# The first edge stage of a graph network: its rolled loop on three engines becomes straight-line code

## What was changed

The loop over iterations is gone: each of the three engines gets all 220 turns written out by the build, with integer turn numbers, so that addresses and wait values are constants. `wait_alone` puts its nop only behind a wait on a register's value; this helper is used by all stages, so waits on constants elsewhere (GpSimd's ahead of the gathers of both edge stages, and the peeled turns of other loops) lose their nop too. Loops of other stages stay loops. The plane's columns are marked in the same turns as before.

```diff
@@ -106,7 +106,8 @@
 def wait_alone(eng, sem, value):
 
     eng.wait_ge(sem, value)
-    eng.nop(nofuse=True)
+    if not isinstance(value, int):
+        eng.nop(nofuse=True)
 
 
 def spread(ap, *shape):
@@ -978,7 +979,7 @@
             return not isinstance(s, int) or s < G0_N
 
         def placing(i, q, odd):
-            return i is not None and not isinstance(i, int) and q % 2 == odd
+            return i is not None and 1 <= i < G0_N // RING and q % 2 == odd
 
         @block.sync
         def _(sp):
@@ -1005,12 +1006,7 @@
                     ).then_inc(s_rows[s % RING], 16)
 
         def turns(eng, step, tail=()):
-            for q in range(RING):
-                step(q, q, 0)
-            with eng.Fori(1, G0_N // RING) as i:
-                for q in range(RING):
-                    step(i * RING + q, q, i)
-            for s in range(G0_N // RING * RING, G0_N):
+            for s in range(G0_N):
                 step(s, s % RING, s // RING)
             for s in tail:
                 step(G0_N + s, (G0_N + s) % RING, None)
@@ -1095,21 +1091,16 @@
                     o.done(v.tensor_tensor(source[:], source[:], source3[:, :, n, :], ALU.subtract))
                     o.settle()
             dve.sem_inc(s_srck, 1)
-            peeled = o.n
 
             def step(s, q, i):
-                first, over = i is not None and isinstance(i, int), i is None
-                if first:
-                    o.n = peeled + 2 * s
-                elif not over and q == 0:
-                    o.enter(i - 1, 2 * RING)
-                if not (first and s < 1 or over and s > G0_N):
+                over = i is None
+                if not (s < 1 or s > G0_N):
                     weigh(s - 1, (q - 1) % RING)
                 if not over:
                     scores(s, q, i)
                     if before_end(s + AHEAD):
                         one_hot(s + AHEAD, (q + AHEAD) % RING)
-                    if first and s == AHEAD:
+                    if s == AHEAD:
                         places = Order(dve, s_place)
                         mine = slice(SCATTERS, SCATTERS + PLANE_EDGES)
                         number_tiles(places, tiles, k["iota"])
@@ -1117,10 +1108,8 @@
                         dve.sem_inc(s_digits, 1)
                     if placing(i, q, 0):
                         mark(column(i, q), q)
-                if not (first and s < 3):
+                if s >= 3:
                     accumulate(s - 3, (q - 3) % RING)
-                if not first and not over and q == RING - 1:
-                    o.leave(G0_N // RING - 1)
 
             turns(dve, step, range(3))
 
```

## The computation

```python
feats = jnp.einsum('nd,hdo->hno', x, Ws) + bs[:, None, :]
...
score = a_s[:, src] + a_d[:, dst] + aw_e[:, None] * elem[None, :] + ab[:, None]
w = jnp.exp(-jax.nn.relu(score / 20.0))
dst_f = feats[:, dst]
seg = lambda vals: jax.ops.segment_sum(vals, src, num_segments=N)
pooled = jax.vmap(lambda wi, fi: seg(wi[:, None] * fi))(w, dst_f)
row_sum = jax.vmap(lambda wi: seg(wi))(w)
out = pooled / row_sum[:, :, None]
```

## The kernel as it stood

| | |
|---|---|
| time, median of 3 | 2744.06 us (2740.74 to 2744.41) |
| profiled execution | 2744.94 us, span 2743.0 us |
| VectorE busy | 1949.9 us (71%), 6138 instructions |
| GpSimd busy | 1678.6 us (61%), 1693 instructions |
| TensorE matmuls busy | 1665.6 us (61%), 11708 |
| ScalarE busy | 1005.6 us (37%), 2718 |
| DMA queues of instructions | 93 packets, 1.03 MB |
| the stage's gathers | 440, from 628.9 to 1197.6 us of the span |

### Profiler output for the unedited kernel

The page is one execution under the profiler, slowest core; times in us unless marked ns, Lnnn a source line. Parts: engine busy times, 40 slices in busy tenths (PEclk is TensorE's granted clock), DMA queues, the critical chain, the costliest instruction groups (busy, mean ns, idle before and its releaser), DMA issues. The chain is left out here.

```text
span 2743.0 us, 52360 instructions
## 1 busy us (share of the span) xinstructions
PE 1665.6 (61%) x11708; PEld 1232.9 (45%) x11709; DVE 1949.9 (71%) x6138; ACT 1005.6 (37%) x2718; POOL 1678.6 (61%) x1693
## 2 busy tenths in 40 slices
PE   0036675714666666635599946856666666430798
PEld 0013343503444444424199944535545555430577
DVE  8988887307988888884544437768888888878424
ACT  0012222302555555531533315524444444431431
POOL 3547777775777777730677777257777777741100
PEclk9998886966999999875899978966666666655799
DMA  8000000006333333311534442133333333725201
GB/s 233 2 5 15 13 13 10 2 2 210 103 103 106 106 105 106 106 52 34 208 98 105 104 125 71 35 88 105 103 104 103 104 105 103 149 66 147 74 10 38
DMA packets 169037, 230.93 MB, mean 84 GB/s; under 512 B 72072, under 2 KB 127060, under 8 KB 168819
## 3 DMA queue, kind: packets, MB, share of 16 engines
q0 software_dynamic: 69328, 139.28, 19.0%
q1 hardware_dynamic: 99616, 90.61, 11.8%
HBM read 190.39 MB, written 39.38 MB: 84 GB/s over the span
## 5 line engine op out<-in xcount | busy, mean ns | idle before, releaser
L2337 POOL DMA_INDIRECT e_rows<-mid_table,rec x488 | 492.3, 1009 | 211.0 <-issue 134.1
L255 POOL DMA_INDIRECT mid_sorted<-p_record,p_row x391 | 409.8, 1048 | 206.1 <-issue 121.0
L1002 POOL DMA_INDIRECT e_rows<-mid_table,e_rec x440 | 427.2, 971 | 150.8 <-issue 101.2
L255 POOL DMA_INDIRECT mid_sorted<-keep_record,keep_row x231 | 225.6, 977 | 85.3 <-issue 69.6
L1188 PE MATMUL e_ps_A<-e_rows,e_hot 128*125 128x260 f32 x880 | 271.4, 435 | 3.5 <-DVE e_rows L1044 3.5
L2603 ACT ACTIVATE room<-room 128x66 f32 x488 | 125.0, 256 | 210.5 <-ACT room L2603 205.9
L1173 PE MATMUL e_ps_T<-e_identb,e_hot 128*125 128x128 bf16 x440 | 78.4, 265 | 179.6 <-DVE e_hot L1025 178.7
L1634 DVE TENSOR_SCALAR x_hT<-x_ps_h,keep_b1T 128x128 f32<-128x128 f32 x256 | 72.2, 345 | 160.1 <-PE x_ps_y L1673 139.5
L2675 PE MATMUL e_ps_mT<-keep_ident,room 128*128 128x128 f32 x488 | 114.2, 412 | 108.3 <-DVE room L2361 108.3
L1188 PEld LDWEIGHTS e_ps_A<-e_rows,e_hot 128*125 128x125 f32 x880 | 166.4, 211 | 22.8 <-DVE e_rows L1044 4.4
L1044 DVE TENSOR_TENSOR e_rows<-e_rows 128x512 f32<-128x512 f32 x220 | 150.8, 685 | 2.5 <-ACT e_rows L1146 1.4
(11 more groups left out here) (609 smaller groups left out, 4456.3 us busy)
## 6 DMA issues: line engine op xcount, KB each, us to landing
mid_expert_in<-p_zrow SPq DMA_DIRECT2D x1, 8192.0 KB
w<-in_L_ffn_w SPq DMA_DIRECT2D x16, 512.0 KB
x_w<-in_L_ffn_w SPq DMA_DIRECT2D x16, 512.0 KB
x_y<-in_L_ffn_b SPq DMA_DIRECT2D x64, 128.0 KB
x_xs<-mid_expert_in SPq DMA_DIRECT2D x64, 128.0 KB
mid_expert_out<-x_y SPq DMA_DIRECT2D x64, 128.0 KB
f_w_all<-in_L_ffn_W SPq DMA_DIRECT2D x16, 512.0 KB
e_rows<-mid_table,rec POOLq DMA_INDIRECT x488
```

Source lines behind the costliest of these rows:

```text
L255: pool.indirect_dma_start(out=to, out_offset=bass.IndirectOffsetOnAxis(ap=row[:, t:t + 1].bitcast(U32), axis=0), in_=record[:, t, :], in_o ...
L1002: pool.indirect_dma_start(out=rows[:, s % RING * 2 + j, :], out_offset=None, in_=k["table"], in_offset=bass.IndirectOffsetOnAxis(ap=rec[:, ...
L2337: pool.indirect_dma_start(out=rows[:, j, q, :], out_offset=None, in_=k["table1"], in_offset=bass.IndirectOffsetOnAxis(ap=rec[:, i * TG + q ...
```

## On the chip

Change in run time: +0.95%.

The changed kernel takes 2769.6 us (median of 7 runs, 2766.28 to 2774.85) against 2743.74 us before (8 runs): ratio 1.0095, 95% interval 1.0084 to 1.0106. It is slower by 26 us, 0.9%; the forecast was 2740.6 us.

A forecast was written before the change was run, and what follows sets the result against it. GpSimd's gathers were taken to bound the stage; 2.5 us from stretched gathers, 0.5 us from the first turn's nops and 0.5 us from drain and peeled turns gave 2744.1 - 3.5 = 2740.6 us, range 2735 to 2747.

The forecast's parts named there:

- GpSimd sets the pace of the stage: In the changed stage, GpSimd's 440 gathers at 1.26 us from start to start set the turn, 2.51 us a pair.
- all of it shortens engines that wait for GpSimd: Dropped branches, register addresses and nops on VectorE, ScalarE and TensorE, two or three nops per turn each, shorten only waiting engines.
- The stretched gathers before the change: Gathers of 1.47 us against 0.95 in the stage; cause left open, a third counted as gain, 2.5 us.
- the 7.7 us: GpSimd's loss against its floor in the stage: 540.2 us taken, 532.5 us for 424 gathers at 1.256 us.
- one late release: A late release of GpSimd in the stage, counted with the stretched gathers in the 7.7 us.
- The other side: Three engines fetching some 200 fresh turns cost 0.5 us per eight turns, 13 us less 3.5: 2754 us; slower: 0.12.
- The nops: Gains of 0.5 us in the stall before the 17th gather, and 0.5 us in the drain and other stages' peeled turns.

## Looking back

### Why the prediction was wrong

The forecast was 2740.6 us, a gain of 3.5 us; measured were 2769.6 us, a loss of 26 us.

**What was right.** GpSimd sets the pace of the stage. A gather takes 0.953 us, the next one starts 0.30 us after it, and a pair costs 2.51 us, before and after; the 78 long gathers are on the path one for one. From the first gather to the last the stage went from 567.8 to 600.0 us; these 32 us are 440 times the rise of the mean gather from 971 to 1044 ns.

**The step that failed** was "all of it shortens engines that wait for GpSimd", taken to mean that it can't do harm. The support for it, VectorE's score step waiting 0.95 us for gathered rows, came from the end of the stage. Over the whole stage only 65 of the 220 score steps had waited for rows, 17.8 us in all, so VectorE's own timing set where its operations fell. Taking the register instructions off VectorE shortened its way from the score step to the multiply of the gathered rows, from 1.04 to 0.87 us (1.56 to 1.38 us in turns that also make marks), and a turn with marks from 2.68 to 2.47 us, now less than the 2.51 us of a pair. Afterwards 140 score steps waited, 107.6 us in all. Before, the score step behind a turn with marks came late, typically 0.55 us after a gather's start, and the multiply 0.2 to 0.4 us after the next gather's start. After, it came as soon as its rows had landed, often 0.30 us after a gather's start, and the multiply 0.09 us ahead of the next gather. A gather that starts up to 0.2 us after the multiply takes 1.40 us on the mean in place of 0.95 us.

**The main cause** of the 26 us is this contention between the multiply and the start of GpSimd's indirect gathers. A caught gather ended 0.82 to 0.83 us after the multiply's end, whenever it had started; the time lost so adds up to 37.6 us, against 6.1 us before. With the multiply's weights read from PSUM, so that it has one SBUF input, and all else of the changed kernel kept, the gathers fell back to a mean of 958 ns and the kernel took 2730.7 us, 38.9 us less. What brought the multiply there is VectorE's shorter code: with an idle memset of 128x280 behind the score step, which restores ways of 1.04 and 1.58 us and a turn with marks of 2.68 us, the changed kernel took 2742.5 us, 27 us less, with more work. Which of the two counts for more, the way or the turn, no run separates.

The Trainium skill, page "SBUF — State Buffer", section "Who interferes with whom", says that a VectorE instruction with two SBUF inputs contends with a GpSimd instruction that reads SBUF. The trace agrees, with 1.43 us against 0.95 us, and with 0.95 us in the same place once one input came from PSUM. The same section calls the shared ports an exclusive lock. For the gather that agrees, as it was held to the multiply's end; the other way around it doesn't show, as a multiply that started 0.04 to 0.4 us into a gather wasn't lengthened (683 ns on the mean of 50) and left the gather at 953 ns. The section also infers that an instruction of the multiply's kind leaves descriptor generation alone; here indirect gathers were stretched, and no run tells which part of their work was held up. The measurement decides.

**The stretched gathers before the change** stood in the rows (up to 1.47 us), and the forecast left their cause open and counted a third of the 7.7 us, which they had lost together with one late release, as a gain. They were the warning: of the 11 over 1.2 us, 9 had the multiply already running at their start and 2 a subtraction with two SBUF inputs. Eight of the 9 fell between 672 and 782 us of the span, while VectorE was catching up with the gathers, and six of those came once per eight turns. Of the 7.7 us, 6.1 were lost beside the multiply. Laying the multiply's line beside the gather's in the timeline would have shown it.

**The other side** was named as three engines fetching fresh code and stretching gathers by 0.5 us more per eight turns, 2754 us. The size of one stretch was about right; the cause was not, and the rate was far too low: 67 long gathers more, not 27, and none of them needs the fetch to explain it: all 78 met the multiply or the subtraction. With an idle VectorE memset added, or the weights in PSUM, the stage fetched as much code (55 and 56 packets against 54) and the long gathers were 16 and 3. Written-out code costs little by itself: with the weights in PSUM in both, it took 2730.7 us and the hardware loop 2727.6 us.

**The nops** were priced at about 1 us in all. Alone, with the loop kept, dropping the nop behind waits on constants made the kernel 8.2 us faster, 2734.4 us, most of it outside the changed stage. So the change was a gain of 8 us and a loss of 35 us (2769.6 - 2734.4). Putting the nops back in the written-out kernel (2775.1 us) didn't help.

### What to carry to other kernels

When GpSimd issues indirect gathers back to back and is the bottleneck, a long VectorE operation with two SBUF inputs can stretch each gather that starts under it until shortly after its own end, so the engines' phase is part of the cost: before speeding up an engine that waits, see where its two-input operations will land against the gathers. A steady stage with few long gathers may only be in a lucky phase, as this one was. The sturdy cure is to take the contention away (one input from PSUM: 2730.7 and 2727.6 us, the best of all runs), not to tune delays.

### What the runs showed of the hardware

- A multiply of 128x512 with both inputs in SBUF that runs at the start of an indirect gather of 0.953 us stretches it until 0.82 to 0.83 us after the multiply's end: by 0.07 us on the mean when it began 0.4 to 0.5 us earlier, by 0.24 us at 0.2 to 0.4, by 0.45 us at up to 0.2, by up to 0.58 us when both start together. In the changed kernel it does nothing when it begins 0.04 us or more after the gather. A subtraction of 125x912 with two SBUF inputs follows the same law. With one input in PSUM the multiply's stretch is 0 in all these places.
- A VectorE operation of the tensor-scalar kind (the one-hots and marks) that ran at the gather's start did nothing of the kind: 136 such gathers in the changed kernel, without a multiply at their start, have a mean of 963 ns and at most 1037 ns.
- The loop's register instructions lengthened VectorE's way here (by 0.17 us between the score step and the multiply); nops behind waits there did not.
- A memset of 128x160 (0.19 us) moved what came behind it by 0.05 us only, one of 128x280 (0.29 us) by 0.17 to 0.20 us.
